# Second attention: the turn of q's rows one step later, in steps 12 and 28 of a unit

### What is the reference?

```python
def _L1_attn_ref(x, q_w1, q_b1, ...):
    ...
    q = split_heads(_mlp(x, q_w1, q_b1, q_w2, q_b2))
    k = split_heads(_mlp(x, k_w1, k_b1, k_w2, k_b2))
    v = split_heads(_mlp(x, v_w1, v_b1, v_w2, v_b2))
    attn = jnp.einsum('bhqd,bhkd->bhqk', q, k) * scale
    attn = jax.nn.softmax(attn, axis=-1)
    out = jnp.einsum('bhqk,bhkd->bhqd', attn, v)
    out = out.transpose(0, 2, 1, 3).reshape(Bx, Nx, C)
    return out @ proj_w + proj_b
```

### Which lines change?

The turn of q's rows, and the copy of it by ScalarE, are issued at the end of steps 12 and 28 instead of 11 and 27. The places in the ring of banks and the counts that are waited for follow from TURN_AT.

```diff
-TURN_AT = (11, 27)
+TURN_AT = (12, 28)
 SUMS_AT = (5, 21)
 RING = STEPS + 2
```

### What did one profiled run look like?

How to read it: one execution, slowest core, us unless ns; L and a number is a source line. 1 busy time by engine, 2 the same in 40 slices (tenths; PEclk the granted TensorE clock), 3 DMA queues, 4 the chain that set the end, 5 groups by cost and what they waited for, 6 DMA issues and landing times.

```text
span 1787.5 us, 24562 instructions
## 1 busy us (share of the span) xinstructions
PE 1444.5 (81%) x7306; PEld 621.8 (35%) x7306; DVE 1064.6 (60%) x2606; ACT 946.7 (53%) x1253; POOL 338.5 (19%) x463
## 2 busy tenths in 40 slices
PE   4656499999989989999999998999999871009992
PEld 2434355555556651222222222222222150005551
DVE  2443466665433328999999998999999066002224
ACT  1233176676644430677777776777777830004441
POOL 3001110010054430000000000000000051754442
PEclk9878599999989995899999999999999975559996
DMA  9400000000013332000000000000000000122215
GB/s 286 120 0 1 0 1 1 1 1 1 1 36 86 85 92 55 1 19 19 19 19 19 19 19 21 19 19 19 19 1 1 24 24 3 53 55 52 57 36 157
DMA packets 71680, 65.24 MB, mean 36 GB/s; under 512 B 8192, under 2 KB 62521, under 8 KB 71175
## 3 DMA queue, kind: packets, MB, share of 16 engines
q1 hardware_dynamic: 67207, 56.27, 11.7%
q0 software_dynamic: 4352, 7.50, 1.4%
HBM read 32.81 MB, written 32.19 MB: 36 GB/s over the span
## 4 chain that ended last, share of the span: by engine, by line
PE 45%; DVE 27%; issue 15%; POOL 6%; ACT 4%; DMA 1%; DVEq 1%; SPq 0%; POOLq 0%; ACTq 0%
DVE m L1668 21%; PE banks L1001 6%; PE banks L1160 5%; PE banks L1069 4%; PE banks L1118 4%; PE banks L1298 3%; POOL slot_rows L613 3%; PE banks L872 3%; PE banks L873 3%; PE banks L874 3%; PE banks L1306 2%; PE banks L866 2%; ACT shared L767 2%; PE banks L1024 2%; PE banks L1147 1%
## 5 line engine op out<-in xcount | busy, mean ns | idle before, releaser
L1668 DVE TENSOR_REDUCE m<-banks 128x1 f32<-128x512 f32 x1024 | 634.5, 684 | 63.1 <-PE banks L1118 62.5
L782 ACT ACTIVATE shared<-banks 128x1024 f32<-128x1024 f32 x512 | 495.3, 1023 | 123.3 <-PE banks L1147 123.3
L1118 PE MATMUL banks<-shared 48*128 48x512 bf16 x1024 | 348.1, 404 | 26.4 <-DMA shared<-k_parts 8.6
L1147 PE MATMUL banks<-shared 51*128 51x512 bf16 x1024 | 261.0, 385 | 25.0 <-ACT shared L767 17.5
L1160 PE MATMUL banks<-shared,v_unit 128*9 128x512 f32 x2048 | 269.3, 598 | 0.9 <-ACT shared L782 0.5
L1118 PEld LDWEIGHTS banks<-shared 48*128 48x128 bf16 x1024 | 84.2, 94 | 429.0 <-DVE m L1668 401.9
L854 ACT ACTIVATE shared<-banks,ffn_b 128x360 f32<-128x360 f32 x96 | 53.8, 560 | 203.6 <-PE banks L1298 203.5
L1001 PE MATMUL banks<-shared,moe_w 128*128 128x512 f32 x288 | 146.7, 592 | 0.0
L1552 DVE TENSOR_TENSOR shared<-shared,banks 128x512 f32<-128x512 f32 x128 | 88.0, 687 | 93.0 <-ACT shared L713 82.1
L704 ACT ACTIVATE shared<-banks 128x512 f32<-128x512 f32 x144 | 85.8, 596 | 88.9 <-PE banks L874 88.9
L866 PE MATMUL banks<-ident,shared 128*128 128x128 f32 x288 | 53.3, 327 | 71.4 <-DVE shared L1355 62.2
(11 more groups left out here) (249 smaller groups left out, 2035.7 us busy)
## 6 DMA issues: line engine op xcount, KB each, us to landing
q_parts<-shared SPq DMA_DIRECT2D x48, 128.0 KB, 2.3
k_parts<-shared SPq DMA_DIRECT2D x48, 128.0 KB, 2.3
shared<-q_parts SPq DMA_DIRECT2D x64, 96.0 KB, 2.6
shared<-k_parts SPq DMA_DIRECT2D x64, 96.0 KB, 2.7
slot_rows<-far_row SPq DMA_DIRECT2D x1, 4455.0 KB, 36.3
shared<-slot_rows SPq DMA_DIRECT2D x8, 556.9 KB, 5.3
token_rows<-zero_row SPq DMA_DIRECT2D x1, 4096.0 KB, 47.2
shared<-token_rows SPq DMA_DIRECT2D x16, 256.0 KB, 5.2
```

The lines of the kernel that those rows point to most:

```text
L782: act.activation(PB[:, (s % 4) * 2 * BLK:(s % 4 + 1) * 2 * BLK], bank(pair_of_banks, 2), ACT.Exp, scale=SCALE1).then_inc(M["d_read"], 1)
L1118: pe.matmul(bank(MAXBANKS[which]), QS[rows, q0:q0 + P], KS[rows, k0:k0 + BLK], start=True, stop=True)\
L1147: last = pe.matmul(bank(first + hh), KS[rows, k0:k0 + P], QM[rows, q0:q0 + BLK], start=True, stop=True)
L1668: dve.tensor_reduce(m_2[:, col:col + 1], bank(MAXBANKS[which]), AX_X, ALU.max).then_inc(M["d_maxread"], 1)
```

### How fast was the old version?

| what | before |
|---|---|
| device time, median of 3 runs | 1790.6 us (1788.57 to 1792.59) |
| the profiled execution, its own time | 1789.28 us |
| its span | 1787.5 us |
| TensorE matmul busy | 1444.5 us (81%) |
| VectorE busy | 1064.6 us (60%) |
| ScalarE busy | 946.7 us (53%) |
| GpSimd busy | 338.5 us (19%) |

### What happened to the run time?

Change in run time: -1.3%.

The changed kernel takes 1768.06 us (1767.91 to 1769.05), beside it the kernel before 1791.36 us: 23.3 us less. The ratio of the runs is 0.9874, 95% interval 0.9859 to 0.9889 (the two medians alone give 0.9870). The span of the profiled execution fell from 1787.5 to 1767.3 us.

A forecast was written before the change was run, and what follows sets the result against it. VectorE was taken to set the pace, starved at each turn. Of 1.43 us idle some 0.5 would stay, saving about 0.93 at each of 30 turns, 28 us: 1763 us predicted, range 1752 to 1780.

The forecast's parts named there:

- VectorE sets the pace and idles 1.43 us at a turn: Second attention, before the change: VectorE runs row maxima back to back, 0.62 us each, but idles 0.84 then 0.59 us per turn.
- ScalarE's wait for the turn's result mostly vanishes: Turn in step 12: ScalarE's exponentials of that step can run while TensorE turns, so its 1.49 us wait should mostly vanish.
- Three maximum tiles instead of one ahead of the turn: TensorE's order in step 12: the turn follows three maximum tiles, leaving about 1.5 us of maxima in the banks.
- 0.5 us of idle time left and 0.93 us saved per turn, 28 us: VectorE at each turn after the change: some 0.5 us idle, about 0.93 us saved; 30 turns give 28 us, at most 43.
- the time for turn, score pair, product and next tile: TensorE from the turn to the next maximum tile after the product: about 2.6 us.
- VectorE's work in that time: VectorE from the turn's start: about 1.5 us of maxima left in the banks, plus one more tile, 0.62 us.
- The way to a slower kernel, two new waits of TensorE for exponentials: TensorE waits for exponentials of steps 11 and 12: 0.5 us more idle per turn, about 1805 us; slower had chance 0.07.

### Why was the prediction right in its direction, and where its reason failed?

**The main cause.** TensorE's turn puts q's rows into a pair of the score banks, ScalarE copies them out, and the scores two places behind the turn need that pair again. In both kernels this copy ends 1.1 us after TensorE has started the scores right behind the turn. Before, TensorE had only that score pair and two maximum tiles (score tiles that VectorE reduces to row maxima) to do in between, 0.61 us. Then it waited 0.58 us, at each of 30 turns, 17.5 us in all; the maximum tile and the values' product behind came late by as much, and VectorE, which sets the pace, went idle 0.59 us for it. One step later the score pair, a maximum tile and the values' product of step 13 stand in between, 1.51 us of work, so the copy ends 0.39 us before its banks are needed, and no matmul waits for it. Nor do the scores right behind the turn wait, as the exponentials of step 12 run while TensorE turns. TensorE's idle time in front of the scores fell from 25.0 to 7.7 us, 17.3 us where the span fell by 20.2.

Two experiments bear this out. With the turn straight behind the scores of step 12, so that again only one maximum tile lies between the product before and the turn, the whole gain was kept (1767.6 us against 1768.1). A copy made longer by 0.19 us cost the kernel before 4.4 us; the changed kernel with it took 1768.8 us, and no matmul waited for the copy there.

**VectorE sets the pace and idles 1.43 us at a turn: right.** The idle time in front of its maxima fell by 19.5 us, and the span by 20.2 us; their busy time is unchanged.

**ScalarE's wait for the turn's result mostly vanishes: right, but it is not the gain.** 1.49 us became 0.17, because ScalarE takes exponentials in that time. The copy ends no earlier behind the turn for it, 1.12 us after the next scores start against 1.13 before.

**Three maximum tiles instead of one ahead of the turn: the step that failed.** The prediction gave one cause for both of VectorE's idle times, too few maximum tiles between the values' product and the turn, and put the saving down to three tiles standing there. The second idle time, 0.59 us, came from TensorE's wait for the copy, which the prediction does not have. The three tiles bring nothing measurable here: with one tile again and the wait still away VectorE idles 0.84 us once, with three 0.60 us and a gap of 0.21, because the turn, now far from the product before it, has only one tile between itself and the product after it. Tile order does matter elsewhere: with the kernel before's product ahead of the scores in the turn's step the time fell to 1781.0 us, and with the changed kernel's next product one tile later to 1759.7 us.

**The size.** Forecast were 0.5 us of idle time left and 0.93 us saved per turn, 28 us. Measured were 0.8 us left and 0.69 us saved per half unit, 20.7 us by the rows and 23.3 by the medians. The term that was too small is the time for turn, score pair, product and next tile: put at 2.6 us, it took 2.92, from the turn's start at 998.70 to VectorE's next start at 1001.62. That list leaves out the maximum tile between score pair and product, which holds TensorE for 0.31 us (999.91 to 1000.22). VectorE's work in that time came out as forecast, 2.92 less the 0.81 of idle time and gap, 2.1 us. That the sum came this near is partly luck: it took the 1.43 us of before as measured, whatever their cause, and no wait for the copy stood in its stretch after, so it counted the end of that wait without knowing of it.

**The way to a slower kernel, two new waits of TensorE for exponentials, did not come about.** The turn in step 12 starts behind the step's tiles with no wait for the exponentials of step 11 in the timeline, and the next scores start at 999.69, when those of step 12 have ended (998.60 + 1.03).

**It is the work behind the turn, not the later place.** With the turn in steps 13 and 29, later still, the next step has no values' product to stand between the turn and the scores that need its banks. TensorE's 0.57 us and VectorE's 0.84 and 0.59 us were all there, at 1788.0 us.

What stays open: no run took TensorE's wait away and kept ScalarE's old order of copy and exponentials. TensorE's waits for exponentials in front of the scores hardly changed (3.1 us before, 3.5 after), so the rows do not point to that order. And 2.6 us of the gain are in no row.

### What carries over to other kernels?

When a piece of extra work takes a place in a ring of buffers, ask who needs that buffer next, and place the work so that the engine that would wait has enough other work in between to cover the read (here 1.51 us where 1.12 are needed, and 0.61 before). TensorE passed its wait of 0.58 us on to the tile and the product behind it and through them to VectorE, so look for such a wait also on engines that do not set the pace. And when a move separates two long pieces, look which piece it now stands next to on the other side.

### What was not expected of the hardware?

When ScalarE's copy of the turn was made in four pieces of 256 columns, of 390 ns mean each on the page of that run's profile, it took 1.21 us in all and not 1.56: three overlaps of about 0.12 us, (1.56 - 1.21) / 3. Splitting one copy of 1024 columns into four so cost 0.19 us. The Trainium skill's page "ScalarE: Activation LUTs", section "What ACT_TABLE_LOAD costs", puts the overlap of activations that follow each other at about 93 ns; the trace's is a little larger.
